# Output projections moved behind the experts, and the scatters of the two expert choices issued one after the other

**Trace summary.** One profiled execution on the slowest core, in us unless ns is written; L12 is line 12 of the kernel. 1 busy time (PEld: TensorE's weight loads), 2 busy tenths in 40 slices (PEclk: granted clock), 3 DMA queues, 4 the chain that ended last, 5 costly groups with the idle time before them and its releaser, 6 DMA issues.

```text
span 313.6 us, 6518 instructions
## 1 busy us (share of the span) xinstructions
PE 290.9 (93%) x1756; PEld 251.8 (80%) x1757; DVE 140.8 (45%) x324; ACT 128.0 (41%) x298; POOL 235.8 (75%) x228
## 2 busy tenths in 40 slices
PE   7798888999988999999999999999999999997990
PEld 7455767989887798988988889889898898986880
DVE  3764884786762433333333333433334333332066
ACT  3784224665554334334333343333433434333050
POOL 3489807777719998994999987999999925777730
PEclk9999997999997999999999999999999999999997
DMA  7999002222622632261271542543444133544345
GB/s 229 368 386 365 9 2 100 100 102 100 235 69 85 183 120 67 85 216 57 64 245 53 184 134 100 199 120 117 156 145 134 50 117 105 156 133 144 117 153 182
DMA packets 27374, 44.57 MB, mean 142 GB/s; under 512 B 3041, under 2 KB 22369, under 8 KB 26338
## 3 DMA queue, kind: packets, MB, share of 16 engines
q1 hardware_dynamic: 21696, 24.41, 23.2%
q0 software_dynamic: 5376, 19.93, 19.9%
q10 hardware_dynamic: 290, 0.08, 0.1%
HBM read 27.89 MB, written 16.52 MB: 142 GB/s over the span
## 4 chain that ended last, share of the span: by engine, by line
PE 80%; DVE 10%; ACT 3%; DMA 3%; issue 3%; SPq 1%; ACTq 0%; DVEq 0%
PE bank L835 35%; PE bank L855 18%; PE bank L768 8%; PE bank L844 5%; PE bank L796 3%; PE bank L805 3%; DMA xs<-in_x 3%; PE bank L928 2%; DVE xs L1173 2%; DVE xs L1171 2%; PE bank L778 2%; PE bank L701 1%; PE bank L784 1%; DVE hT L954 1%; ACT work_a L570 1%
## 5 line engine op out<-in xcount | busy, mean ns | idle before, releaser
L835 PE MATMUL bank<-gu_h,parts_j 128*128 x312 | 102.5, 410 | 0.6 <-issue 0.6
L835 PEld LDWEIGHTS bank<-gu_h,parts_j 128*128 128x128 f32 x312 | 56.5, 191 | 11.7 <-issue 0.8
L835 PE MATMUL bank<-gu_l,parts_j 128*128 x156 | 62.2, 399 | 0.0
L855 PE MATMUL bank<-dn_h,parts_j 128*128 x312 | 56.9, 281 | 1.6 <-DVE parts_j L1151 1.6
L1151 DVE TENSOR_TENSOR parts_j<-bank,parts_j 128x512 fp32r<-128x512 f32 x39 | 27.0, 692 | 69.4 <-ACT parts_j L633 69.4
L855 PEld LDWEIGHTS bank<-dn_h,parts_j 128*128 128x128 f32 x312 | 50.2, 188 | 5.1 <-issue 1.8
L1146 DVE TENSOR_TENSOR work_j<-bank,work_j 128x512 f32<-128x512 f32 x39 | 27.0, 692 | 54.8 <-PE bank L835 54.8
L638 ACT ACTIVATE work_j<-bank 128x256 f32<-128x256 f32 x39 | 15.0, 385 | 87.0 <-PE bank L855 87.0
L377 POOL DMA_INDIRECT rows<-xn,slots_i x32 | 31.5, 983 | 17.7 <-issue 9.4
L855 PE MATMUL bank<-dn_l,parts_j 128*128 x156 | 43.7, 280 | 0.0
L768 PE MATMUL bank<-win_h,hT 128*128 128x512 f32 (+1 forms) x128 | 34.2, 355 | 3.6 <-DVE small L1080 3.6
(11 more groups left out here) (152 smaller groups left out, 489.8 us busy)
## 6 DMA issues: line engine op xcount, KB each, us to landing
st_gu<-in_w_gu POOLq DMA_DIRECT2D x6, 1024.0 KB, 5.1
rows<-parts_j SPq DMA_DIRECT2D x1, 4992.0 KB, 22.0
work_j<-rows SPq DMA_DIRECT2D x39, 128.0 KB, 2.3
rows<-work_j SPq DMA_DIRECT2D x39, 128.0 KB, 1.8
work_j<-in_w_dn POOLq DMA_DIRECT2D x6, 512.0 KB, 4.3
st_gu<-in_w_gu SPq DMA_DIRECT2D x2, 1024.0 KB, 14.6
work_a<-in_x POOLq DMA_DIRECT2D x4, 512.0 KB, 4.0
result<-xs SPq DMA_DIRECT2D x8, 256.0 KB, 2.1
```

Source lines behind the costliest of these rows:

```text
L835: ins = pe.matmul(bank[2 * up + u][:, :], a[:, u, k, :], c, start=(n == 0), stop=(n == 3 * KD - 1))
L855: ins = pe.matmul(bank[6][:, 0:D], a[:, u, c, :], b_, start=(n == 0), stop=(n == 3 * KI - 1))
```

**Starting point.**

- measured time: 315.88 us (313.5 to 317.6)
- the profiled execution's own time: 315.41 us
- its span in the profile: 313.6 us
- TensorE busy: 290.9 us, 93%
- VectorE busy: 140.8 us, 45%
- ScalarE busy: 128.0 us, 41%
- GpSimd busy: 235.8 us, 75%
- granted TensorE clock over the span: 0.984
- TensorE's share of the chain that ended last: 80%

**Reference program.**

```python
xn = _layernorm(x)
# mixer, per batch
h = (xn - mean) / sqrt(var + eps) * ln_w + ln_b
Q, K, V = split(h @ W_in + b_in, 3)              # 256 -> 3 x 256
Q, K = rope_half(Q), rope_half(K)                # first half of each row is rotated
A = sum(K / norm(K) * V, axis=tokens)            # one row of 256 per batch
s = (A[:, None, :] * Q) @ W_out + b_out + xn
# experts: the two largest router logits of a token, weights from their softmax
top_v, top_i = top_k(softmax(xn @ gate_weight.T), 2)
for each expert e, w = its weight for each token (0 if not chosen):
    gate, up = split(xn @ gu[e].T, 2)            # 256 -> 2 x 512
    y += w * ((silu(gate) * up) @ dp[e].T)       # 512 -> 256
out = x + s * silu(y)
```

**Change tried.**

`project_out` is called for no batch in the attention stage. Its operand, Q weighed with A, is written for all batches into the place of `hT` (the transposed input, which nothing reads again once the batch's `project` is done), and all eight calls stand behind the last job, interleaved with the weighing of the experts' rows pair by pair. `y_lo` and `y_hi`, which lay in `hT`, move to weight buffers that are free by then. VectorE adds the projection from the bank to `ss`, and GpSimd puts `xn` + bias there beforehand, in one operation per tile instead of two. `W_out` is split by GpSimd behind the split for expert 1, and no longer by ScalarE and VectorE ahead of the attention stage. In the attention stage both `project` calls of a batch come ahead of the `mix` of the batch before, and the last `mix` comes behind the first job's `half`s. GpSimd issues all 16 scatters of `c` = 0 and then the 16 of `c` = 1; the first four loads of rows wait for the second kind only if they hold rows of a later expert than 0. The split for expert 1 waits for no part of expert 0's split any longer.

```diff
         pool.wait_ge(s_slots, 1)
...
-            for t in range(NT):
...
-                for c in range(TOPK):
+            for c in range(TOPK):
+                for t in range(NT):
...
                     pool.indirect_dma_start(
                         rows, bass.IndirectOffsetOnAxis(slots_i[:, c, t:t + 1], axis=0),
-                        xn[:, t, :], None).then_inc(s_scat, 16)
+                        xn[:, t, :], None).then_inc(s_scat[c], 16)
...
                 high(hi[:, e % RW, :, :], staged)
+                if staged is not st_dn and e == 1:
+                    pool.wait_ge(s_scat[1], 16 * NT)
+                    pool.sem_inc(s_all, 1)
...
             def add_input(tiles):
                 pool.wait_ge(s_bout, 16)
-                pool.wait_ge(s_sum, tiles[-1] // TPB + 1)
+                pool.wait_ge(s_xn_act, NT - POOL_TILES)
                 for t in tiles:
-                    pool.tensor_tensor(ss[:, t, :], ss[:, t, :], xn[:, t, :], ALU.add).then_inc(s_added, 1)
-                for t in tiles:
-                    pool.wait_ge(s_added, t + 1)
-                    pool.tensor_tensor(ss[:, t, :], ss[:, t, :], bout[:, :], ALU.add).then_inc(s_biased, 1)
+                    pool.tensor_tensor(ss[:, t, :], xn[:, t, :], bout[:, :], ALU.add).then_inc(s_biased, 1)
+
+            def out_weights():
+                pool.wait_ge(s_wout, 16)
+                high(wout_h[:, :, :], wout)
+                pool.tensor_tensor(wout_l[:, :, :], wout, wout_h[:, :, :].bitcast(F32), ALU.subtract).then_inc(s_ol, 1)
...
-            pool.wait_ge(s_first_lo, FIRST_PARTS)
-            pool.sem_inc(s_ready, 1)
             pool.wait_ge(s_jobs, 1)
             for e in range(1, E):
...
                     weights()
+                    out_weights()
...
             for b in range(B - 1):
                 project(b + 1, 0)
-                mix(b, b % 2)
+                project(b + 1, 1)
                 if b == 0:
                     rank()
-                project(b + 1, 1)
-                if b == 0:
-                    pe.wait_ge(s_ol, 1)
+                if b == B - 2:
                     pe.wait_ge(s_ranks, 1)
-                project_out(b)
-            pe.wait_ge(s_right, TPB * B)
-            turn(0, 0, 0, bank[1])
-            mix(B - 1, (B - 1) % 2)
+                    turn(0, 0, 0, bank[7])
+                mix(b, b % 2)
+            pe.wait_ge(s_right, TPB * (B - 1) + 1)
+            turn(1, 1, 0, bank[1])
...
             half(0, 0, at, 0)
             half(0, 0, at, 1)
-            project_out(B - 1)
-            turn(1, 1, 0, bank[5])
+            mix(B - 1, (B - 1) % 2)
...
-            for t in range(NT):
-                pe.wait_ge(s_lo[t], 16)
-                pe.matmul(bank[t // 2][:, (t % 2) * D:(t % 2 + 1) * D], diag[:, t, 0, :], y_lo[:, t, :],
-                          start=(t % 2 == 0), stop=False)
-            for t in range(NT):
-                pe.wait_ge(s_hi[t], 16)
-                ins = pe.matmul(bank[t // 2][:, (t % 2) * D:(t % 2 + 1) * D], diag[:, t, 1, :], y_hi[:, t, :],
-                                start=False, stop=(t % 2 == 1))
-                if t % 2 == 1:
-                    ins.then_inc(s_f, 1)
+            def weigh(k):
+                past(pe, s_g, k - GATES + 1)
+                for c, (y, arrived) in enumerate(((y_lo, s_lo), (y_hi, s_hi))):
+                    for t in (2 * k, 2 * k + 1):
+                        pe.wait_ge(arrived[t], 16)
+                        ins = pe.matmul(bank[k % GATES][:, (t % 2) * D:(t % 2 + 1) * D], diag[:, t, c, :], y[t],
+                                        start=(c == 0 and t % 2 == 0), stop=(c == 1 and t % 2 == 1))
+                ins.then_inc(s_f, 1)
+            project_out(0)
+            for k in range(NT // 2):
+                if k + 1 < B:
+                    project_out(k + 1)
+                weigh(k)
...
+            def sum_out(k):
+                dve.wait_ge(s_att, k + 1)
+                two = ss[:, 2 * k:2 * k + 2, :].rearrange("p t d -> p (t d)")
+                dve.tensor_tensor(two, bank[OUT_BANKS[k % 2]][:, :], two, ALU.add).then_inc(s_sum, 1)
...
+            sum_out(0)
             for k in range(NT // 2):
+                if k + 1 < NT // 2:
+                    sum_out(k + 1)
                 finish(k)
```

More of the change, by code:

```diff
@@ L37 @@
 XA_PIECES = 4
+OUT_BANKS = (7, 5)
 FIRST_GU = 4
 FIRST_PARTS = 6
+AHEAD_LOADS = 4
+FIRST_LOW = {1: (0,), 2: (1,), 3: (2,), 4: (3,), 5: (4,), 6: (5,)}
 DIAGONALS_AFTER = {5: range(0, NT // 2), 6: range(NT // 2, NT)}
@@ L143, in moe_mix_kernel @@
         jobt = sb("jobt", [1, JOBS * E])
+        needed = sb("needed", [1, AHEAD_LOADS], I32)
         def cutter(tensor, size):
@@ L166, in moe_mix_kernel, with tiles_of @@
                       for n in range(2))
-        y_lo, y_hi = (hT[:, n * HT:(n + 1) * HT].bitcast(F32).rearrange("p (t d) -> p t d", t=NT)
-                         for n in range(2))
+        def tiles_of(tensor, *dims):
+            names = "abcd"[:len(dims)]
+            flat = tensor.rearrange(f"p {' '.join(names)} -> p ({' '.join(names)})").bitcast(F32)
+            return [flat[:, n:n + D] for n in range(0, math.prod(dims), D)]
+        free = (E - 2) % RW
+        y_lo = tiles_of(gu_h[:, free, :, :], KD, 2 * I) + tiles_of(gu_l[:, free, :, :], KD, 2 * I)
+        y_hi = (tiles_of(win_h[:, :, :], KD, 3 * D) + tiles_of(win_l[:, :, :], KD, 3 * D)
+                + tiles_of(dn_h[:, free, :, :], KI, D))
         diag = xn[:, :, :].rearrange("p t (c q) -> p t c q", c=TOPK)
@@ L178, in moe_mix_kernel @@
         win = cut(KD, 3 * D)
-        wout = cut(KD, D)
         brow = cut(3 * D)[0:1, :]
         winf = cut(KD, 3 * D)
-        cut = cutter(work_a, 4608)
+        wout = work_a[:, NT * D:NT * D + KD * D].rearrange("p (k d) -> p k d", k=KD)
+        cut = cutter(work_a, NT * D)
         qk = cut(2, TPB, 2, D)
@@ L188, in moe_mix_kernel @@
         x_again = work_a[:, 0:NT * D].rearrange("p (t d) -> p t d", t=NT)
-        cut = cutter(sb("parts_a", [P, 1024], F32R), 1024)
-        yT_h, yT_l = (cut(KD, TPB * P) for n in range(2))
         small = sb("small", [P, 12])
@@ L220, in moe_mix_kernel @@
         s_xa = sem("s_xa")
-        s_zero = sem("s_zero"); s_zfill = sem("s_zfill"); s_scat = sem("s_scat")
+        s_zero = sem("s_zero"); s_zfill = sem("s_zfill"); s_all = sem("s_all")
+        s_scat = [sem(f"s_scat{n}") for n in range(TOPK)]
         s_yst = [sem(f"s_yst{n}") for n in range(2)]
@@ L227, in moe_mix_kernel @@
         s_wgs = sem("s_wgs"); s_wgl = sem("s_wgl"); s_wh = sem("s_wh"); s_wl = sem("s_wl")
-        s_oh = sem("s_oh"); s_ol = sem("s_ol")
+        s_ol = sem("s_ol")
         s_ready = sem("s_ready"); s_lnd = sem("s_lnd"); s_lndb = sem("s_lndb"); s_shift = sem("s_shift")
@@ L235, in moe_mix_kernel @@
         s_ahead = sem("s_ahead"); s_slots = sem("s_slots"); s_jobs = sem("s_jobs"); s_wts = sem("s_wts")
-        s_qkv = sem("s_qkv"); s_rot = sem("s_rot"); s_right = sem("s_right"); s_rope = sem("s_rope"); s_kn = sem("s_kn")
+        s_qkv = sem("s_qkv"); s_rot = sem("s_rot"); s_right = sem("s_right"); s_rope = sem("s_rope"); s_kn = sem("s_kn"); s_prod = sem("s_prod")
         s_kv = sem("s_kv"); s_mix = sem("s_mix"); s_amix = sem("s_amix"); s_qTp = sem("s_qTp")
         s_yTh = sem("s_yTh"); s_yTl = sem("s_yTl"); s_att = sem("s_att"); s_sum = sem("s_sum")
-        s_added = sem("s_added"); s_biased = sem("s_biased")
+        s_biased = sem("s_biased")
         s_jT = sem("s_jT"); s_jxh = sem("s_jxh"); s_jx = sem("s_jx"); s_gate = sem("s_gate"); s_up = sem("s_up")
@@ L310, in _, with early_load @@
             sp.dma_start(st_gu[:, :, :], w_gu[:, 1, :, :]).then_inc(s_stgu1, 16)
-            sp.wait_ge(s_scat, 16 * TOPK * NT)
+            sp.sem_inc(s_all, 1)
+            sp.wait_ge(s_jobs, 1)
+            sp.wait_ge(s_scat[0], 16 * NT)
+            def early_load(j):
+                sp.wait_ge(s_all, sp.value_load(needed[0:1, j:j + 1], min_val=1, max_val=2))
+                load(j, j % 2)
             for j in range(2):
-                load(j, j % 2)
+                early_load(j)
             sp.wait_ge(s_first_lo, FIRST_PARTS)
+            sp.sem_inc(s_ready, 1)
             sp.dma_start(st_dn, w_dn[:, 1, :, :]).then_inc(s_stdn1, 16)
-            for j in range(2, 4):
-                load(j, j % 2)
+            for j in range(2, AHEAD_LOADS):
+                early_load(j)
+            sp.wait_ge(s_scat[1], 16 * NT)
             with sp.Fori(1, (JOBS - 3) // 2) as i:
@@ L370, in _ @@
             pool.wait_ge(s_zfill, 16)
-            for t in range(NT):
[L372 to L375, removed]
-                for c in range(TOPK):
+            for c in range(TOPK):
+                for t in range(NT):
+                    if t < POOL_TILES:
+                        pool.wait_ge(s_xn, t + 1)
+                    else:
+                        pool.wait_ge(s_xn_act, t - POOL_TILES + 1)
                     pool.indirect_dma_start(
```

(137 more changed lines are left out.)

8 lines of the change are left out of this document (removed).

**Forecast.** TensorE was taken to set the time, with GpSimd's splits limiting the gain: 315.9 - 12.4 (experts end earlier) + 7.7 (longer tail) = 311.2 us. Likeliest 310.8 us, as GpSimd's wait might be shorter; range 307.0 to 314.5.

**Outcome.** New time over old: 0.9933, so faster.

The changed kernel took 313.09 us (median of 20 runs, 311.14 to 315.32) against 314.62 us before (20 runs), a ratio of 0.9933 with a 95% interval of 0.9909 to 0.9958: 1.5 us or 0.7% faster. Beside a later run of experiments it was measured again: 312.76 us against 315.26 us, ratio 0.9913 (0.9879 to 0.9946).

The account below looks back on a forecast made before the run.

Parts of the forecast that it names:

- The attention stage: Up to the experts: TensorE sets the time; without eight projections there, expert 0 could start some 16 us earlier.
- shorter waits: TensorE around 48 us and 92 us: GpSimd's scatters no longer hold the first job, adding 3 to 5 us.
- GpSimd's chain: GpSimd's split for expert 2 ends at 128.3 us, wanted at 125.4; TensorE waits about 3 us.
- its 32 scatters still end at 87.2 us, since the slots come no earlier: GpSimd before its split for expert 1: the scatters' end stays at 87.2 us, and that split starts there.
- the rival of the forecast: In the experts: GpSimd delays several, attention stage gains 8 us less, tail grows as computed: 317 us; no own chance given.
- The clock behind the wait: TensorE after waiting for GpSimd: a lower clock costs about 1 us of the experts' 13.4 us gain.
- Behind the experts: Last down product to end: TensorE's eight projections and 32 weighing products make it 30.4 us, 7.7 longer; VectorE only trails.
- The sum: Whole kernel: 315.9 - 12.4 + 7.7 = 311.2 us; likeliest put at 310.8 in case GpSimd's wait is shorter.
- The base of 315.9 us: Whole kernel before the change: the 315.9 us from which the forecast subtracted its gain and added the longer tail.

**Why the prediction was right in direction and too large in size.**

The time was forecast at 310.8 us, some 5 us below before, and the medians show 1.5 us (2.5 us in the second comparison). The main cause is that the change takes about 13.7 us off the way to the experts, and that most of it is given back in two places: 5.8 and 4.4 us (in two profiles) at expert 2, whose weights GpSimd has not split in time, the low clock behind that wait included, and 6.9 us behind the experts, where the projections now stand. With GpSimd's two pieces of work ahead of the split for expert 2 put later, the kernel took 308.5 us instead of 313.1; with the projections left out it took 302.0 us.

- *The attention stage.* The forecast was that TensorE sets the pace there and that expert 0 could start some 16 us earlier, 12 from the eight projections and 3 to 5 from shorter waits. The pace was TensorE's, but the start was less early: the first product of expert 0 moved from 95.03 to 82.18 us and that of expert 1, behind all eight places of the projections, from 117.46 to 103.77 us, 13.7 earlier (14.2 in the second profile), with a granted clock of 0.63 before and 0.61 after at the first products. What failed are the shorter waits: those of TensorE from 40 us to its second job add up to 5.5 us in both profiles of the changed kernel and to 5.8 before, 0.3 us less and not 3 to 5. Both halves of the change are needed for the gain. With the scatters in the old order TensorE stood still for 15.6 us ahead of the first job and the kernel took 325.7 us; the new order of the scatters in the old kernel made no difference (ratio 1.0006).
- *GpSimd's chain.* It was forecast that the split for expert 2 would come too late and that TensorE would wait about 3 us for it. The wait came, 2.65 us of idle time and 3.0 from product to product, but its size was right by luck, as two errors cancelled. TensorE wanted the weights at 128.1 us (103.77 plus the five jobs' 24.3) and not at 125.4, and GpSimd had them at 130.9 and not at 128.3. Since GpSimd's chain ends last here, only the second error cost time, and the step that failed is "its 32 scatters still end at 87.2 us, since the slots come no earlier". The 32 took 42.2 us instead of 40.9, in both profiles, as three of them took 1.3 to 1.6 us, and the first one started at 47.31 and 46.70 us instead of 46.29 (in the kernel without projections at 46.11, so that part changes from one execution to the next). In the first profile the scatters ended at 89.5 us, and the split for expert 2 began at 117.06 instead of 114.4. So TensorE was 10.7 us ahead at expert 2 and not 13.4. With the `W_out` split alone put later (2.4 us of GpSimd) the kernel took 310.6 us, 2.5 less than the changed one. That GpSimd would delay several experts, the rival of the forecast, did not happen: behind expert 2 TensorE waited for no weights, and the split for expert 3 itself waited 4.16 us for TensorE.
- *The clock behind the wait.* It was put at 1 us. In the first profile the granted clock was 0.50 from 131.5 to 137.0 us, the 1.2 GHz level, after 2.65 us in which TensorE did nothing; the job that it delayed took 2.8 us longer than its neighbours. In the second profile the same place had 0.80 and cost 1.4 us, and in the kernel without projections 1.00 and nothing. So this term is 0 to 2.8 us from one trace to the next. Over the 20 runs the two with a mean clock of 0.994 took 311.3 and 311.6 us, the four at or below 0.975 took 314.3 to 315.3; the mean clock is not all of it, as the fastest, 311.1 us, had 0.982.
- *The jobs.* They took 4.89 us instead of 4.87, which over the 29 left after expert 2 began is 0.5 us. The forecast had nothing for it, and the cause stays open. It is not the projections' place alone: with only the order of the scatters changed in the old kernel the jobs took 4.89 us as well, and in the changed kernel without the projections 4.87.
- *Behind the experts.* Forecast 30.4 us from the last down product to the end, 7.7 more than before; measured 29.6 and 29.7, 6.9 and 7.0 more. The mechanism was right: TensorE needs 8 x (1.38 + 1.73) us and VectorE only trails it, while before VectorE ended last. Without the projections 20.5 us remained, so they cost 9.1 us there.
- *The sum.* In the first profile 13.7 - 3.0 - 2.8 - 0.5 leaves 7.4 us ahead at the last down product (measured 7.3), and minus 6.9 leaves 0.4; in the second 14.2 - 3.0 - 1.4 - 0.5 leaves 9.3, and minus 7.0 leaves 2.3. The forecast had 12.4 - 7.7 = 4.7. The base of 315.9 us was also the median of three runs only; over 20 it is 314.6.

The Trainium skill, in "TensorE: Matmul & The Clock Gate", Part 1 on the clock gate, says that the gate has the two levels and that the number of products which a kernel runs at the low one at its start varies from run to run. These traces show the like in the middle of a kernel: a wait of the same length was followed by 0.50, 0.80 and 1.00.

**What to carry to other kernels.**

When work is taken off the busiest engine, ask of each helper engine when its next product was due and when it will be due now: here GpSimd had 5.8 us to spare at expert 2 (ready at 136.0, wanted at 141.8) and began that split only 5.0 us earlier (117.06 instead of 122.05), so a gain of 13.7 us was 2.9 us more than it could follow. On a helper's chain, order work by when it is wanted; two pieces that nothing needed until much later stood in front of the one that TensorE waited for, and moving them was worth 4.6 us, about two to three times what the whole change brought (1.5 and 2.5 us in its two comparisons). Work moved behind a long stage is free only where another engine ends last there; the end of the old kernel was VectorE's at 1.33 us a pair, and 3.1 us of TensorE a pair replaced it.

**What the runs showed of the hardware.**

After 2.6 to 2.7 us without work, TensorE's next job took 0, 1.4 or 2.8 us longer than its neighbours, at a granted clock of 1.00, 0.80 and 0.50, in three traces of kernels that are the same up to there. After the 15.6 us without work in the kernel with the old scatter order, the granted clock at the first products was 0.50 and the twelve took 5.48 us; without that stop they took 4.4 us at 0.61 in the changed kernel, and later ones 2.8. An indirect DMA kept GpSimd for 0.96 us in most cases, plus 0.30 between two of them, but in the changed kernel three of the 32 scatters, the same three in every trace, took 1.34 to 1.61 us, where before the longest behind the first was 1.16. Their order did not make them longer, as with the scatters back in the old order the same three took 1.60, 1.35 and 1.35 us, nor did the projections, as without them they took 1.61, 1.34 and 1.35; what did stays open.
